# Down projection of a mixture-of-experts layer: upper part of hid against upper and lower weights in one matmul, partial sums added by DVE

## The chip, the core and the metric

The kernel runs on one core of a Trainium2 chip. The core has five engines that work side by side and wait for each other through semaphores: PE (matmuls; "PEld" is its weight load, which overlaps the matmuls), DVE, ACT, POOL and SP, which only issues DMAs here. Matmuls write into eight PSUM banks of 512 float32 columns for each of 128 partitions; DVE and ACT read them from there. The metric is the time of one execution on the device in microseconds. A difference under 0.5% is taken as no change.

## What is computed

A vision transformer layer on 16 images with 37 tokens each (592 tokens, width 192): patch embedding, attention with 12 heads, a layer norm, and a feed-forward layer with 8 experts, of which each token uses the best two. The change touches the end of that feed-forward layer:

```
gu = jnp.minimum(jnp.einsum('bsh,ehf->bsef', hidden_states, Wgu) + bgu, LIMIT)
gate, up = gu[..., :I], jnp.maximum(gu[..., I:], -LIMIT)
activated = (up + 1.0) * gate * jax.nn.sigmoid(gate * ALPHA)
down = jnp.einsum('bsei,eih->bseh', activated, Wd) + bd
sel = jnp.take_along_axis(down, topk_idx[..., None], axis=2)
output = jnp.sum(sel * router_scores[..., None], axis=2)
...
h = _layernorm(h + output)
```

The kernel computes all 8 experts for every token and multiplies the hidden values by the token's share for that expert (zero for six of them), so that one accumulation over all experts gives `output`.

## The kernel before

The tokens lie in five tiles of 128 (the last has 80): part 0 is tiles 0 and 1, part 1 tiles 2 to 4. The 8 x 192 hidden columns are cut into 12 blocks of 128. A **unit** is one part and one block: units 0 to 11 are part 0 (256 tokens), 12 to 23 part 1 (336 tokens). For each unit the engines form this line:

- PE, `gate_up`: ten matmuls, five for gate and five for up. Every float32 factor is split into an upper float32r part and a lower rest, and a product is upper x upper + upper x lower + lower x upper. `gates` on DVE reads both results out of PSUM (tiles `gate`, `up`).
- ACT: `sig` from `gate`. PE, `spreads`: one matmul that spreads the shares over the block's 128 rows; ACT copies it out of its bank (`spread`). POOL: `sig_w` = sig x spread, then `glu` = sig_w x gate. For units 22 and 23 DVE makes `glu`.
- DVE, `hidden`: `hid` = up x glu. ACT, `hidden_hi`: `hid_hi`, the upper part. DVE, `hidden_lo`: `hid_lo` = hid - hid_hi.
- PE, `down`: for each token tile of the part three matmuls of 192 columns into the tile's accumulator `acc(i)`: hid_hi x experts_hi, hid_lo x experts_hi, hid_hi x experts_lo. The 128 (or 80) token columns of hid are the loaded weights, the 192 columns of the down projection are what moves. The first unit of a part also adds the bias `bd` in two matmuls per tile.

All engines run one loop over steps `u` = 0 to 26, in which each handles the units that are due: gate_up of unit u, spread about two units behind, hid four, hid_lo five and down six; three catch-up steps for each of these shorten the lag later on. Steps 15 and 20 hold two downs. In step 24 PE has no gate_up; there it adds the layer's input `h1` of tiles 2 to 4 into the accumulators with a matmul against the identity (line 1226). Tiles 0 and 1 get `h1` on DVE instead (`sum_h1`, line 874, in step 15), which copies them to `y2`.

After the loop DVE finishes the layer norm: `results(0)` for tiles 0 and 1, then `sum_stats(2, 3, 4)` (statistics of each tile, straight out of PSUM, line 887, and their aggregation, line 891), a square root on ACT, and `results(1)`; ACT makes the result of tile 4. SP stores in three DMAs.

Banks: tiles 0, 1 and, after them, 4 accumulate in bank 4, tile 2 in 5, tile 3 in 7. `spreads` writes bank 3, and bank 7 for the odd units 3 to 11. In front of the feed-forward layer bank 7 holds transposed `h1`, which DVE reads at lines 735 and 738 (`h1_rests`).

## Time and profile before

| what | value |
|---|---|
| median of 3 runs | 132.18 us (132.17 to 132.62) |
| the profiled execution: its own time | 132.57 us |
| its span, first to last instruction | 130.8 us |
| PE busy | 115.9 us, 89% |
| DVE busy | 107.2 us, 82% |
| POOL busy | 95.9 us, 73% |
| ACT busy | 68.5 us, 52% |
| mean granted clock of PE | 0.99 of full speed (2.4 GHz) |

The profiled execution is 0.39 us above the median and lies within the range of the runs; 1.8 us of its own time lie outside the span. Times in the rows are microseconds from the start of the span. The feed-forward loop runs from about 61 us to 126 us. A PE row's duration includes the flow through the array, so neighbours overlap: what a matmul costs is the distance from one start to the next.

### The profile page before, as it was taken

The page shows a single profiled execution, that of the slowest core. Times are in us where ns is not written, and L with a number is a line of the kernel's source. Part 1 is how long each engine was busy: PE and PEld are TensorE (multiplying, and loading weights), DVE is VectorE, ACT ScalarE, POOL GpSimd, SP SyncE. Part 2 cuts the span into 40 slices and gives each one's busy share as a digit, 9 for nine tenths or more (in the row PEclk, how much of TensorE's full clock was granted, in tenths as well). Part 3 has the DMA queues.
Part 4 walks back from the last instruction along what each step waited for, and adds up shares of the span by engine and source line. Part 5 has one row for each costly group of instructions (what it writes and reads, how often), then busy time and mean ns, then how long its engine had stood idle before and what let it go on. Part 6 is the DMA issues. An engine that isn't in the chain of part 4 may idle for free.

```text
span 130.8 us, 2798 instructions
## 1 busy us (share of the span) xinstructions
PE 115.9 (89%) x955; PEld 107.1 (82%) x955; DVE 107.2 (82%) x267; ACT 68.5 (52%) x160; POOL 95.9 (73%) x104
## 2 busy tenths in 40 slices
PE   6966599999799999999799997979999999999750
PEld 2465599989689999899698996979999989999640
DVE  5989176979867589779889799999999899697971
ACT  4286036754766636877474554345654454456511
POOL 7499999999999848858057979946578987764100
PEclk9999999999999999999999999999999999999996
DMA  4999900000745541200000000000000000000012
GB/s 91 351 405 328 385 18 0 5 3 6 211 119 136 172 130 23 100 5 0 0 0 0 8 0 0 0 0 0 5 0 0 5 0 5 0 0 0 0 60 79
DMA packets 4160, 8.66 MB, mean 66 GB/s; under 512 B 443, under 2 KB 1419, under 8 KB 4147
## 3 DMA queue, kind: packets, MB, share of 16 engines
q1 hardware_dynamic: 4146, 8.50, 20.2%
q8 instruction: 7, 0.11, 0.4%
q14 instruction: 7, 0.05, 0.1%
HBM read 8.04 MB, written 0.45 MB: 65 GB/s over the span
## 4 chain that ended last, share of the span: by engine, by line
PE 56%; DVE 19%; POOL 9%; issue 7%; DMA 3%; ACT 2%; DVEq 1%; SPq 1%; POOLq 0%
PE bank L1143 17%; PE bank L1186 11%; PE bank L1005 6%; DVE hid_lo L868 5%; PE bank L1042 3%; POOL we_sb L348 3%; DVE hid L859 3%; DMA we_raw<-w_emb 3%; PE bank L1058 3%; PE bank L1083 3%; PE bank L970 2%; PE bank L1069 2%; POOL we_sb L351 2%; POOL we_sb L353 2%; PE bank L1166 2%
## 5 line engine op out<-in xcount | busy, mean ns | idle before, releaser
L422 POOL TENSOR_TENSOR sig_w<-sig,spread 128x256 f32<-128x256 f32 (+1 forms) x24 | 22.9, 953 | 16.0 <-DVE hid L859 6.6
L571 ACT ACTIVATE sig<-gate 128x256 f32<-128x256 f32 (+1 forms) x24 | 10.8, 452 | 21.5 <-DVE gate L836 21.5
L393 POOL TENSOR_TENSOR experts_lo<-stage,experts_hi 128x704 fp32r<-128x704 f32 x12 | 20.1, 1685 | 1.7 <-ACT experts_hi L492 1.6
L429 POOL TENSOR_TENSOR glu<-sig_w,gate 128x256 f32<-128x256 f32 (+1 forms) x22 | 19.7, 894 | 1.7
L1186 PE MATMUL bank<-experts_hi,hid_hi 128*128 128x192 f32 (+1 forms) x60 | 16.6, 277 | 2.7 <-DVE hid_lo L868 2.7
L868 DVE TENSOR_TENSOR hid_lo<-hid,hid_hi 128x256 fp32r<-128x256 f32 (+1 forms) x24 | 17.3, 732 | 0.1
L1186 PE MATMUL bank<-experts_hi,hid_lo 128*128 128x192 f32 (+1 forms) x60 | 16.2, 270 | 0.0
L1186 PE MATMUL bank<-experts_lo,hid_hi 128*128 128x192 f32 (+1 forms) x60 | 16.2, 270 | 0.0
L1143 PE MATMUL bank<-h_ahi,experts_hi 128*128 128x256 f32 (+1 forms) x48 | 15.0, 313 | 0.0
L836 DVE TENSOR_SCALAR gate<-bank,sm 128x256 f32<-128x256 f32 (+1 forms) x24 | 12.4, 518 | 3.0 <-PE bank L1143 2.9
L1143 PE MATMUL bank<-h_alo,experts_hi 128*128 128x256 f32 (+1 forms) x48 | 14.4, 299 | 0.0
L1143 PE MATMUL bank<-h_bst,experts_hi 128*128 128x256 f32 (+1 forms) x48 | 14.4, 299 | 0.0
L1143 PE MATMUL bank<-h_ahi,experts_lo 128*128 128x256 f32 (+1 forms) x48 | 14.3, 299 | 0.0
L1186 PEld LDWEIGHTS bank<-experts_hi,hid_hi 128*128 128x128 f32 (+1 forms) x60 | 11.0, 183 | 4.1 <-DVE hid_lo L868 3.9
L1143 PE MATMUL bank<-h_bst,experts_lo 128*128 128x256 f32 (+1 forms) x48 | 14.3, 298 | 0.0
L562 ACT ACTIVATE hid_hi<-hid 128x256 fp32r<-128x256 f32 (+1 forms) x24 | 10.7, 451 | 6.9 <-DVE hid L859 6.5
L842 DVE TENSOR_SCALAR up<-bank,bu 128x256 f32<-128x256 f32 (+1 forms) x24 | 12.4, 518 | 1.3 <-PE bank L1143 0.8
L859 DVE SCALAR_TENSOR_TENSOR hid<-up,glu 128x256 f32<-128x256 f32 (+1 forms) x24 | 13.2, 560 | 0.3 <-POOL glu L429 0.2
L1186 PEld LDWEIGHTS bank<-experts_lo,hid_hi 128*128 128x128 f32 (+1 forms) x60 | 11.0, 183 | 0.0
L1186 PEld LDWEIGHTS bank<-experts_hi,hid_lo 128*128 128x128 f32 (+1 forms) x60 | 11.0, 183 | 0.0
L582 ACT ACTIVATE spread<-bank 128x256 f32<-128x256 f32 (+1 forms) x24 | 9.6, 401 | 1.1 <-PE bank L1166 1.1
L970 PE MATMUL bank<-x_hi,we_sb 128*128 128x296 f32 x36 | 7.2, 315 | 3.2 <-POOL we_sb L353 3.1
(164 smaller groups left out, 348.3 us busy)
## 6 DMA issues: line engine op xcount, KB each, us to landing
stage<-w_experts SPq DMA_DIRECT2D x12, 352.0 KB, 3.2
x_raw<-x_t SPq DMA_DIRECT2D x6, 296.0 KB, 5.0
we_raw<-w_emb SPq DMA_DIRECT2D x1, 480.0 KB, 4.0
wqk_raw<-w_qk SPq DMA_DIRECT2D x1, 384.0 KB, 6.2
out<-result SPq DMA_DIRECT2D x2, 192.0 KB, 2.0
sm<-small SPq DMA_DIRECT2D x1, 271.5 KB, 6.4
sel_raw<-sel SPq DMA_DIRECT2D x1, 240.0 KB
wv_raw<-w_v SPq DMA_DIRECT2D x1, 192.0 KB, 6.6
```

The lines of the kernel that those rows point to most:

```text
L393: pool.tensor_tensor(experts_lo[:, lot, cols], stage[:, k % STAGES, :], experts_hi[:, lot, cols].bitcast(F32), ALU.subtract).then_inc(spli ...
L422: pool.tensor_tensor(sig_w[:, r, 0:n], sig[:, r, 0:n], spread[:, r, 0:n], ALU.mult)\
L429: pool.tensor_tensor(glu[:, r, 0:n], sig_w[:, r, 0:n], gate[:, u % GU_RING, 0:n], ALU.mult)\
L562: act.activation(hid_hi[:, r, 0:n], hid[:, r, 0:n], ACT.Copy).then_inc(hid_hi_done, 1)
L571: act.activation(sig[:, u % RING, 0:n], gate[:, u % GU_RING, 0:n], ACT.Sigmoid, scale=ALPHA)\
L836: dve.tensor_scalar(gate[:, r, 0:n], bank[GATE_BANK[u % 2]][:, 0:n], sm[:, COL["bg"][0] + t:COL["bg"][0] + t + 1], LIMIT, ALU.add, ALU.min)\
L842: dve.tensor_scalar(up[:, r, 0:n], bank[UP_BANK[u % 2]][:, 0:n], bu1[:, t:t + 1], LIMIT + 1.0, ALU.add, ALU.min).then_inc(up_done, 1)
L859: dve.scalar_tensor_tensor(out=hid[:, r, 0:n], in0=up[:, u % GU_RING, 0:n], scalar=1.0 - LIMIT, in1=glu[:, r, 0:n], op0=ALU.max, op1=ALU.m ...
L868: dve.tensor_tensor(hid_lo[:, r, 0:n], hid[:, r, 0:n], hid_hi[:, r, 0:n].bitcast(F32), ALU.subtract).then_inc(hid_lo_done, 1)
L970: return pe.matmul(bank[b][:, 0:HALF], we_sb[:, c, w], x[:, c % X_RING, half * HALF:(half + 1) * HALF], start=start, stop=stop)
L1143: mm = pe.matmul(ps, wt[:, lot, w], h[:, t0:t0 + n], start=(k == 0), stop=(k == 4))
L1186: mm = pe.matmul(acc(i), h[:, u % RING, cols], wt[:, t // TL, down_weights(t)], start=False, stop=(t == FT - 1 and k == 2), skip_group_che ...
```

## The change

The upper and lower expert weights now lie in one tile `experts`, the bias parts in one tile `bd_sb`. Each token tile has two accumulators side by side in one bank: half 0 (columns 0 to 191) and half 1 (192 to 383). `hid_hi` times [upper, lower] weights is one matmul of 384 columns that fills both halves; `hid_lo` times the upper weights still goes into half 0. The bias is one matmul of 384 columns. The last unit (23) keeps three matmuls of 192 columns, all into half 0, since half 1 has then been read.

Someone must add the halves and `h1`. `sum_h1` (tiles 0, 1) gets a second addition. For tiles 2 to 4 the identity matmuls are gone; `sum_lower` on DVE adds half 1 and `h1` into `y2` after the down of unit 22, and `sum_halves` adds half 0 after unit 23. Statistics and results read `y2`. Five accumulators of 384 columns need whole banks: tiles 0 and 3 take bank 4, 1 and 4 bank 7, 2 bank 5, and `spreads` has only bank 3 left.

```
-        DOWN_BANK = (4, 4, 5, 7, 4)
+        DOWN_BANK = (4, 7, 5, 4, 7)
-            return 7 if 3 <= u < FT and u % 2 else 3
+        SPREAD_BANK = 3
...
             def sum_h1(i):
                 dve.wait_ge(down_ps, tiles_down(FT - 1))
-                dve.tensor_tensor(y2[:, i, :], acc(i), h1[:, i, :], ALU.add).then_inc(y2_done, 1)
+                dve.tensor_tensor(y2[:, i, :], acc(i, 0), h1[:, i, :], ALU.add).then_inc(y2_half, 1)
+                dve.wait_ge(y2_half, i + 1)
+                dve.tensor_tensor(y2[:, i, :], y2[:, i, :], acc(i, 1), ALU.add).then_inc(y2_done, 1)
+            def sum_lower(i):
+                dve.wait_ge(down_ps, tiles_down(UNITS - 2) - (TILES - 1 - i))
+                dve.tensor_tensor(y2[0:rows, i, :], acc(i, 1), h1[0:rows, i, :], ALU.add).then_inc(y2_half, 1)
+            def sum_halves(i):
+                dve.wait_ge(down_ps, tiles_down(UNITS - 1) - (TILES - 1 - i))
+                dve.wait_ge(y2_half, i + 1)
+                dve.tensor_tensor(y2[0:rows, i, :], y2[0:rows, i, :], acc(i, 0), ALU.add).then_inc(y2_done, 1)
...
-                    if i < 2:
-                        dve.wait_ge(y2_done, i + 1)
-                    else:
-                        dve.wait_ge(down_ps, tiles_down(UNITS - 1) - (TILES - 1 - i))
-                    dve.bn_stats(stats[0:rows, i, :], before_norm(i)).then_inc(stats2_done, 1)
+                    if i >= 2:
+                        sum_halves(i)
+                    dve.wait_ge(y2_done, i + 1)
+                    dve.bn_stats(stats[0:rows, i, :], y2[0:rows, i, :]).then_inc(stats2_done, 1)
...
                 for v in due(u, LO):
+                    if v == UNITS - 1:
+                        sum_lower(2)
                     hidden_lo(v)
+                    if v == UNITS - 1:
+                        sum_lower(3)
+                        sum_lower(4)
...
-                if u == 3:
-                    pe.wait_ge(h1_lo_done, 4)
-                before = [v for v in range(u) if spread_bank(v) == spread_bank(u)]
-                if before:
-                    pe.wait_ge(spread_done, before[-1] + 1)
+                if u:
+                    pe.wait_ge(spread_done, u)
...
                     if t == 0:
-                        if i == TILES - 1:
-                            pe.wait_ge(y2_done, 2)
-                        for k, wt in enumerate((bd_hi, bd_lo)):
-                            pe.matmul(acc(i), route_st[:, i * P:i * P + rows], wt[:],
-                                      start=(k == 0 and i != 1), stop=False, skip_group_check=True)
-                    for k, (h, wt) in enumerate(((hid_hi, experts_hi), (hid_lo, experts_hi),
-                                                 (hid_hi, experts_lo))):
-                        mm = pe.matmul(acc(i), h[:, u % RING, cols], wt[:, t // TL, down_weights(t)],
-                                       start=False, stop=(t == FT - 1 and k == 2), skip_group_check=True)
+                        if part == 0 and i == 1:
+                            pe.wait_ge(h1_lo_done, 4)
+                        if part == 1 and i > a:
+                            pe.wait_ge(y2_done, i - a)
+                        pe.matmul(acc_both(i), route_st[:, i * P:i * P + rows], bd_sb[:].rearrange("e s d -> e (s d)"),
+                                  start=True, stop=False, skip_group_check=True)
+                    if u < UNITS - 1:
+                        pe.matmul(acc_both(i).rearrange("t (s d) -> t s d", s=2), hid_hi[:, u % RING, cols],
+                                  experts[:, :, t // TL, down_weights(t)], start=False, stop=False,
+                                  skip_group_check=True)
+                    else:
+                        pe.wait_ge(y2_half, i + 1)
+                        for wt in (experts_hi, experts_lo):
+                            pe.matmul(acc(i, 0), hid_hi[:, u % RING, cols], wt[:, t // TL, down_weights(t)],
+                                      start=False, stop=False, skip_group_check=True)
+                    mm = pe.matmul(acc(i, 0), hid_lo[:, u % RING, cols], experts_hi[:, t // TL, down_weights(t)],
+                                   start=False, stop=(t == FT - 1), skip_group_check=True)
                     mm.then_inc(down_ps, 1)
...
-                if u == UNITS:
-                    for i in range(*PARTS[1]):
-                        rows = LAST if i == TILES - 1 else P
-                        pe.matmul(acc(i), ident[:, 0:rows], h1[:, i, :], start=False, stop=False,
-                                  skip_group_check=True)
```

On DVE, the end of the program before, from the `hid_lo` of units 22 and 23 (one row) to the last statistics:

```order
L868 TENSOR_TENSOR hid_lo<-hid,hid_hi 128x336 [waits down_ps,hid_hi_done] x2
L897 RECIPROCAL rstd<-std 128x2 [waits std2_done]
L907 TENSOR_SCALAR result<-y2,mv,rstd 128x192 [waits rstd2_done]
L907 TENSOR_SCALAR result<-y2,mv,rstd 128x192
L887 BN_STATS stats<-bank5 128x6 [waits down_ps]
L887 BN_STATS stats<-bank7 128x6 [waits down_ps]
L887 BN_STATS stats<-bank4 80x6 [waits down_ps]
```

The same place after the change, from the `hid_lo` of unit 22 on:

```order
L868 TENSOR_TENSOR hid_lo<-hid,hid_hi 128x336 [waits down_ps,hid_hi_done]
L881 TENSOR_TENSOR y2<-bank5,h1 128x192 [waits down_ps]
L868 TENSOR_TENSOR hid_lo<-hid,hid_hi 128x336 [waits down_ps,hid_hi_done]
L881 TENSOR_TENSOR y2<-bank4,h1 128x192 [waits down_ps]
L881 TENSOR_TENSOR y2<-bank7,h1 80x192 [waits down_ps]
L906 RECIPROCAL rstd<-std 128x2 [waits std2_done]
L916 TENSOR_SCALAR result<-y2,mv,rstd 128x192 [waits rstd2_done]
L916 TENSOR_SCALAR result<-y2,mv,rstd 128x192
L887 TENSOR_TENSOR y2<-y2,bank5 128x192 [waits y2_half,down_ps]
L896 BN_STATS stats<-y2 128x6 [waits y2_done]
L887 TENSOR_TENSOR y2<-y2,bank4 128x192 [waits y2_half,down_ps]
L896 BN_STATS stats<-y2 128x6 [waits y2_done]
```

A `sum_lower` now stands between the last two `hid_lo`, two more behind them, and each statistic has a `sum_halves` in front (that of tile 4 follows the rows shown).

On PE, the down of unit 23 before (tiles 2 and 3; tile 4 follows alike):

```order
L1186 MATMUL bank5<-experts_hi,hid_hi 128x192 [waits hid_lo_done]
L1186 MATMUL bank5<-experts_hi,hid_lo 128x192
L1186 MATMUL bank5<-experts_lo,hid_hi 128x192
L1186 MATMUL bank7<-experts_hi,hid_hi 128x192
L1186 MATMUL bank7<-experts_hi,hid_lo 128x192
L1186 MATMUL bank7<-experts_lo,hid_hi 128x192
```

And after: the downs of units 22 (first six rows) and 23 (two tiles of it):

```order
L1195 MATMUL bank5<-experts,hid_hi 128x384 [waits hid_lo_done]
L1203 MATMUL bank5<-experts,hid_lo 128x192
L1195 MATMUL bank4<-experts,hid_hi 128x384
L1203 MATMUL bank4<-experts,hid_lo 128x192
L1195 MATMUL bank7<-experts,hid_hi 80x384
L1203 MATMUL bank7<-experts,hid_lo 80x192
L1201 MATMUL bank5<-experts,hid_hi 128x192 [waits y2_half,hid_lo_done]
L1201 MATMUL bank5<-experts,hid_hi 128x192
L1203 MATMUL bank5<-experts,hid_lo 128x192
L1201 MATMUL bank4<-experts,hid_hi 128x192 [waits y2_half]
L1201 MATMUL bank4<-experts,hid_hi 128x192
L1203 MATMUL bank4<-experts,hid_lo 128x192
```

Three instructions per tile became two, except in the last unit, where each tile waits for its `sum_lower` too.

## Rows read from the trace of the kernel before

**Rows 1.** Page, part 4: the chain that ended last, by engine.
```profile
PE 56%; DVE 19%; POOL 9%; issue 7%; DMA 3%; ACT 2%; DVEq 1%; SPq 1%; POOLq 0%
```
**Rows 2.** Stretches: length, busy us of PE, PEld, DVE, ACT, POOL; clock; DMA.
```profile
78.00:82.00 4.00, 3.22 (x28) 3.01 (x27) 4.00 (x17) 1.92 (x7) 3.65 (x5) 1.00 0.00 0
94.00:98.00 4.00, 4.00 (x32) 4.00 (x32) 4.00 (x9) 2.46 (x6) 2.52 (x4) 1.00 0.00 0
```
**Rows 3.** Chain in order of time: start, length, engine, line, instructions.
```profile
34.83 0.19 PE bank L1037
...
81.04 1.21 PE bank L1143 x10
...
91.16 0.65 PE bank L1186 x6
...
100.33 0.27 PE bank L1186 x3
...
112.95 1.56 PE bank L1143 x10
```
**Rows 4.** Timeline, step 8: start, length, instruction, [idle before <- releaser].
```profile
77.64 0.80 ACT L582 ACTIVATE spread<-bank 128x256 f32<-128x256 f32 x2
...
80.12 0.36 PE L1186 MATMUL bank<-experts_hi,hid_hi 128*128 128x192 f32 x1 [0.78 <-DVE hid_lo L868]
```
**Rows 5.** Timeline of DVE, around `sum_h1` in step 15 and behind it.
```profile
97.80 0.61 DVE L874 TENSOR_TENSOR y<-bank,h 128x192 f32<-128x192 f32 x2
98.33 0.55 DVE L836 TENSOR_SCALAR gate<-bank,sm 128x336 f32<-128x336 f32 x1
...
99.67 0.51 DVE L859 SCALAR_TENSOR_TENSOR hid<-up,glu 128x336 f32<-128x336 f32 x1 [0.16 <-POOL glu L429]
...
101.59 0.57 DVE L836 TENSOR_SCALAR gate<-bank,sm 128x336 f32<-128x336 f32 x1 [0.27 <-PE bank L1143]
102.35 0.57 DVE L842 TENSOR_SCALAR up<-bank,bu 128x336 f32<-128x336 f32 x1 [0.20 <-PE bank L1143]
```
**Rows 6.** Timeline: `hid_lo` of DVE beside POOL's instructions.
```profile
103.03 1.07 POOL L429 TENSOR_TENSOR glu<-sig_w,gate 128x336 f32<-128x336 f32 x1
103.25 1.22 DVE L868 TENSOR_TENSOR hid_lo<-hid,hid_hi 128x336 fp32r<-128x336 f32 x1
...
118.09 0.50 DVE L868 TENSOR_TENSOR hid_lo<-hid,hid_hi 128x336 fp32r<-128x336 f32 x1
118.13 1.23 POOL L422 TENSOR_TENSOR sig_w<-sig,spread 128x336 f32<-128x336 f32 x1 [0.70 <-ACT spread L582]
```
**Rows 7.** Timeline, steps 19 to 23: waits of PE and DVE.
```profile
108.20 0.35 PE L1186 MATMUL bank<-experts_hi,hid_hi 128*128 128x192 f32 x1 [0.44 <-DVE hid_lo L868]
...
113.79 0.57 DVE L836 TENSOR_SCALAR gate<-bank,sm 128x336 f32<-128x336 f32 x1 [0.93 <-PE bank L1143]
...
119.06 0.57 DVE L836 TENSOR_SCALAR gate<-bank,sm 128x336 f32<-128x336 f32 x1 [0.47 <-PE bank L1143]
```
**Rows 8.** Timeline, the end: downs of units 22 and 23, statistics.
```profile
123.24 1.14 DVE L868 TENSOR_TENSOR hid_lo<-hid,hid_hi 128x336 fp32r<-128x336 f32 x2
...
123.36 0.48 ACT L562 ACTIVATE hid_hi<-hid 128x336 fp32r<-128x336 f32 x1 [0.89 <-DVE hid L859]
...
123.80 0.36 PE L1186 MATMUL bank<-experts_hi,hid_hi 128*128 128x192 f32 x1 [0.20 <-DVE hid_lo L868]
...
123.99 0.27 PE L1186 MATMUL bank<-experts_hi,hid_lo 128*128 128x192 f32 x1
...
124.30 0.16 DVE L897 RECIPROCAL rstd<-std 128x2 f32<-128x2 f32 x1
...
124.49 0.67 DVE L907 TENSOR_SCALAR result<-y,mv,rstd 128x192 f32<-128x192 f32 x2
...
125.04 0.27 PE L1186 MATMUL bank<-experts_lo,hid_hi 128*128 128x192 f32 x1
...
125.36 0.97 DVE L887 BATCH_NORM_STATS2 stats<-bank 128x6 f32<-128x192 f32 x3 [0.19 <-PE bank L1186]
```
**Rows 9.** Groups of DVE, 64 to 131 us: count, busy us, mean ns.
```profile
L874 DVE TENSOR_TENSOR y<-bank,h 128x192 f32<-128x192 f32 x2 | 0.6, 342 | 0.0
L887 DVE BATCH_NORM_STATS2 stats<-y 128x6 f32<-128x192 f32 x2 | 0.6, 342 | 0.0
```

More of the change, by code:

```diff
@@ L139, in build_program @@
             wv_raw = sb(early, "wv_raw", [P, 2, D])
-        experts_hi = sb(ctx, "experts_hi", [P, LOTS, LOT], F32R)
-        experts_lo = sb(ctx, "experts_lo", [P, LOTS, LOT], F32R)
+        experts = sb(ctx, "experts", [P, 2, LOTS, LOT], F32R)
+        experts_hi, experts_lo = experts[:, 0], experts[:, 1]
         ctx_t = sb(ctx, "ctx_t", [P, 2, PADDED])
@@ L224, in build_program @@
         hid_hi_done, hid_lo_done, down_ps = sem("hid_hi_done"), sem("hid_lo_done"), sem("down_ps")
-        y2_done, stats2_done, mv2_done, std2_done, rstd2_done, result_done = (
-            sem(n) for n in ("y2_done", "stats2_done", "mv2_done", "std2_done", "rstd2_done", "result_done"))
+        y2_half, y2_done, stats2_done, mv2_done, std2_done, rstd2_done, result_done = (
+            sem(n) for n in ("y2_half", "y2_done", "stats2_done", "mv2_done", "std2_done", "rstd2_done", "result_done"))
         def col(name, rows=P):
@@ L259, in tiles_down, with acc, acc_both @@
             return sum(PARTS[part][1] - PARTS[part][0] for part, _ in units[:u + 1])
-        def acc(i):
+        def acc(i, half):
             rows = LAST if i == TILES - 1 else P
-            j = i if i < 2 else 0
-            return bank[DOWN_BANK[i]][0:rows, j * D:(j + 1) * D]
+            return bank[DOWN_BANK[i]][0:rows, half * D:(half + 1) * D]
+        def acc_both(i):
+            rows = LAST if i == TILES - 1 else P
+            return bank[DOWN_BANK[i]][0:rows, 0:2 * D]
         def expert_weights(t, half):
@@ L474, in _ @@
             act.activation(wr_sb[:, :, 0], router_weights(), ACT.Copy).then_inc(const_hi_done, 1)
-            act.activation(bd_hi[:], col("bd"), ACT.Copy).then_inc(const_hi_done, 1)
+            act.activation(bd_hi, col("bd"), ACT.Copy).then_inc(const_hi_done, 1)
             act.activation(bu1[:], col("bu"), ACT.Copy, bias=1.0).then_inc(bu1_done, 1)
@@ L581, in _ @@
                         act.wait_ge(sigw_done, v - RING + 1)
-                    act.activation(spread[:, v % RING, 0:n], bank[spread_bank(v)][:, 0:n], ACT.Copy)\
+                    act.activation(spread[:, v % RING, 0:n], bank[SPREAD_BANK][:, 0:n], ACT.Copy)\
                         .then_inc(spread_done, 1)
@@ L597, in _ @@
             act.wait_ge(shift2_done, 1)
-            act.activation(result[0:LAST, i, :], acc(i), ACT.Identity, bias=shift2[0:LAST, :],
+            act.activation(result[0:LAST, i, :], y2[0:LAST, i, :], ACT.Identity, bias=shift2[0:LAST, :],
                            scale=rstd[0:LAST, i:i + 1]).then_inc(last_done, 1)
@@ L906, in results @@
                     rows = LAST if i == TILES - 1 else P
-                    dve.tensor_scalar(result[0:rows, i, :], before_norm(i), mv[0:rows, i, 0:1],
+                    dve.tensor_scalar(result[0:rows, i, :], y2[0:rows, i, :], mv[0:rows, i, 0:1],
                                       rstd[0:rows, i:i + 1], ALU.subtract, ALU.mult).then_inc(result_done, 1)
@@ L1160, in spreads @@
                     pe.wait_ge(route_lo_done, part + 1)
-                if u == 3:
-                    pe.wait_ge(h1_lo_done, 4)
-                before = [v for v in range(u) if spread_bank(v) == spread_bank(u)]
-                if before:
-                    pe.wait_ge(spread_done, before[-1] + 1)
-                pe.matmul(bank[spread_bank(u)][:, 0:n], sel_sb[:, t * P:(t + 1) * P], route_st[:, t0:t0 + n],
+                if u:
+                    pe.wait_ge(spread_done, u)
+                pe.matmul(bank[SPREAD_BANK][:, 0:n], sel_sb[:, t * P:(t + 1) * P], route_st[:, t0:t0 + n],
                           start=True, stop=True).then_inc(spread_ps, 1)
```

13 lines of the change are left out of this document (6 added, 7 removed).

## Prediction

> **What bounds the kernel now.** I read the chain of waits first. PE holds 56% of it and DVE 19% [rows 1], so PE time is worth something, but not everywhere. Then the stretches of 4 us. In part 0 of the feed-forward loop DVE is busy all the time and PE is not (78 to 82 us: DVE 4.00, PE 3.22); in part 1 both are full (94 to 98 us: 4.00 and 4.00) [rows 2]. A PE that gets faster gains nothing where PE already waits for DVE, and where both are full only until DVE is what ends last. So I looked in the timeline for DVE's waits for PE, which are what faster downs can shorten: 0.27 and 0.20 us behind unit 16 [rows 5], 0.93 and 0.47 us in steps 21 and 23 [rows 7]. One more thing stretches DVE: `hid_lo` takes 0.50 us alone but 1.22 us when POOL's multiplication began just before it, and ends shortly after POOL's does; where `hid_lo` began first, POOL's took 1.23 us [rows 6]. The two exclude each other, and tens of ns decide who waits.
>
> Last the end of the program. Behind the last `hid_lo` (ends 123.24 + 1.14 = 124.38) DVE has `results(0)` to do while PE runs the last down, and then meets the finished tile 2 at 125.36 after waiting only 0.19 us [rows 8]. DVE and PE are nearly balanced there, so work added to DVE at this place is on the path.
>
> **The matmuls, per tile.** Six matmuls of 192 columns take 0.65 us, 0.108 each; with 80 token columns three take 0.27, 0.09 each [rows 3]. Ten of 256 columns take 1.21 us and ten of 336 take 1.56 [rows 3], so a further column costs (0.156 - 0.121) / 80 = 0.44 ns. I estimate a matmul of 384 columns at 0.156 + 48 x 0.44 ns = 0.177 us. A full tile then costs 0.177 + 0.108 = 0.285 instead of 0.324, 0.04 less; the 80-token tile 0.177 + 0.09 against 0.27, nothing. That is 0.08 us per unit in either part (two full tiles each). Bias: 0.216 to 0.177, 0.04 less for four tiles. All of it: 23 units x 0.08 + 0.16 = 2.0 us of PE time.
>
> The Trainium skill, TensorE: Matmul & The Clock Gate, section Back-to-back issue gap, puts the distance of matmuls at N / 2.4 + 2.5 ns. By it 384 columns would take 162 ns, an estimate, and the four units that count below would save 0.52 instead of 0.4 us; for 336 columns it would be 142 ns where the chain shows 156, so I keep the chain's slope.
>
> **Where the gain arrives.** In part 0 nowhere: DVE is full. From 86 us on PE gets ahead, but DVE is full as well, and then `sum_h1` comes. Before, its two additions cost 98.33 - 97.80 = 0.53 us until the next instruction [rows 5]. Now there are four. Each takes 0.342 [rows 9]; two independent ones start 0.61 - 0.34 = 0.27 apart, and one that needs its predecessor's result starts 0.03 after its end, as the first result does after the reciprocal (124.49 against 124.30 + 0.16) [rows 8]. So 0.37 + 0.27 + 0.37 + 0.27 = 1.28 us, 0.75 more. What covers it are DVE's waits in the next two steps, 0.16 + 0.27 + 0.20 = 0.63 us [rows 5], two of them waits for a PE that is itself earlier now. I take the two as cancelling: no gain and no loss up to step 19. Uncovered it costs up to 0.75; if the saved PE time got through instead, up to 0.8 is won.
>
> At 108.20 PE waits for `hid_lo` again [rows 7]: whatever it was ahead is lost. From there the downs of step 19 (one), 20 (two), 21 and 22 (one each) are on the path, and they end in DVE's waits of 0.93 and 0.47 us for PE, which leave room for it. Five x 0.08 = 0.4 us gained at the gate of unit 23. **Term 1: -0.4 us**, between -1.3 (with the 0.8 and a little more at the end) and +0.75.
>
> **Moves without cost.** One bank for `spreads` makes the second spread of step 8 wait for ACT's copy of the first, which is half of the pair at 77.64 with 0.80 us: about 0.4 us of PE. Right behind it PE waits 0.78 us for DVE [rows 4], so it is hidden; without that cover it costs 0.4. The identity matmuls stood where PE waits for the `hid_lo` of unit 21; taking them out gives nothing back. Statistics from `y2` instead of PSUM: 0.342 [rows 9] against (0.97 + 2 x 0.07) / 3 = 0.37 [rows 8], under 0.1 in all. Nothing of SP's queue moves.
>
> **The end.** Start from the end of unit 22's `hid_lo`, 123.74 (0.50 after 123.24). Before, the last `hid_lo` starts at 123.88, when ACT's `hid_hi` is there (123.36 + 0.48) [rows 8]. Now `sum_lower(2)` stands ahead of it and needs tile 2 of unit 22's down. PE starts that down at 123.80; the first matmul after a wait takes 0.19 to the next instead of 0.11 [rows 8], so the 384-column one about 0.25; the second then starts at 124.05, is through 0.27 later and DVE sees it 0.05 after that (as 125.36 stands to 125.04 + 0.27). So `sum_lower(2)` starts at 124.37, and `hid_lo` 0.27 later at 124.64: **0.76 us late**. What is queued behind is everything: the last down, and all of DVE's rest.
>
> From the start of the last `hid_lo` DVE now has, one behind the other: `hid_lo` 0.42 (to the next start), two `sum_lower` 0.54, the reciprocal 0.19, two results 0.60, and three pairs of `sum_halves` and statistic, each 0.37 + 0.34 - 0.06 = 0.65, with 0.07 for the end of the last: 3.77 us. Before, from 123.88 to the last statistic's end at 125.36 + 0.97 = 126.33 it was 2.45. PE is no longer last: its last down starts at 125.2 and tile 4 is done near 126.4, while DVE comes to it after 127.5. **Term 2: 0.76 + 3.77 - 2.45 = +2.1 us.** What follows (aggregation, root, results, stores) is as before. Bounds: 1.6, if the round trip DVE-PE-DVE is half as long, and 2.5, if each dependent start costs 0.1 instead of 0.03.
>
> **Sum:** 132.57 - 0.4 + 2.1 = 134.27 against the profiled execution; that lies 0.39 above the median of the runs, so 133.9 us.
>
> **Rivals.**
> 1. *All of the PE time is won.* The mutual exclusion makes DVE's fullness partly waiting; a PE that runs ahead could shift phases so that DVE keeps up. For it: a `hid_lo` that wins costs 0.50, not 1.22. Against it: DVE is full in part 0 with PE waiting. Then -2.0 + 2.1, 132.3 us: no slower. It decides from the point where DVE's steps fall under PE's. Two lost races fewer on top (0.72 each) would make it 130.8, faster.
> 2. *Races won or lost.* Two `hid_lo` more that lose to POOL: +1.4, 135.3; two fewer: 132.5.
> 3. *`sum_h1` is not covered:* +0.75, 134.7.
> 4. *The wide matmul is slow.* Its moving operand is two runs far apart in `experts`. If that halves the rate, a full tile costs 0.177 more, three tiles 0.53 a unit in part 1 and PE bounds everything: 12 x 0.35 + 11 x 0.53 = 10 us, 144 us. Against it: the matmul of line 1037 reads 12 repeats of a run of 37 elements for its 444 columns and takes 0.19 us [rows 3], 0.43 ns a column. The Trainium skill, PSUM — Partial Sum Buffer, section Specifications (TRN2), says that any non-contiguous access pattern slows matmuls significantly, beside PSUM's 8-byte lines; on the PSUM side the 384 columns here are contiguous, and that row does not show it for the moving side.
> 5. *The change doesn't do what it says:* DVE's additions hide behind PE at the end. PE would have to end after 127; it has no work for that.
>
> The clock: with the identity matmuls gone PE rests longer near 121 us. The granted clock was 1.00 through a wait of 0.78 us [rows 2, 4]; were it halved for the last downs, only the first tile of unit 22 is on the path, +0.25.
>
> **Chances.** Forecast (133.2 to 134.5): 0.55. Rival 3 or two races lost (134.5 to 135.4): 0.17. Races won, or a shorter round trip (132.5 to 133.2): 0.14. Rival 1: 0.09, of which 0.04 under 131.5. Rival 4: 0.05. For a range that leaves out 2 in 10 at most I take 132.6 to 135.2. A measurement tells 0.5%, 0.66 us, from no change: faster (under 131.52) 0.04, same (to 132.84) 0.12, slower 0.84.
>
> **What would show it.** Right: 384-column starts 0.17 to 0.18 apart; DVE idle 0.5 us or more ahead of `sum_lower(2)`; the last statistic about 3.8 us after the last `hid_lo` starts; the gate of unit 23 about 0.4 us earlier. Wrong: the gate of unit 23 more than 1 us earlier or any later; PE waiting for `spread` copies in step 8 with nothing behind to hide it; DVE waiting for PE in `sum_halves`.

## The result and the profile after

The changed kernel takes 134.77 us in the median of four runs (134.33, 134.39, 135.15 and 137.05) against 132.4 of the kernel before, run beside it (132.17 to 132.73): slower, ratio 1.0161 [1.0133, 1.019]. The run of 137.05 was disturbed; here and below such runs are left out of the ratios. The profiled execution of the changed kernel took 134.33 us, 1.76 more than that of before; its span grew from 130.8 to 132.5 us.

The page first: busy times of the engines and the shares of the chain that ended last.

```profile
PE 114.2 (86%) x887; PEld 103.9 (78%) x887; DVE 109.0 (82%) x275; ACT 68.5 (52%) x160; POOL 95.5 (72%) x104
...
PE 38%; DVE 22%; POOL 19%; issue 11%; DMA 3%; ACT 2%; DVEq 1%; SPq 1%; POOLq 0%; ACTq 0%
```

PE is busy for 1.7 us less (115.9 before), DVE for 1.8 more (107.2). PE's share of the chain fell from the 56% of [rows 1] to 38%. Not all of PE's 1.7 us is the wide matmuls: with three identity matmuls put back as a filler (experiment 5) PE is busy for 115.1 us, so 0.9 of it goes with them. With that filler, narrow against wide matmuls (experiments 6 and 5) is 117.2 against 115.1 us, 2.1 less, which is about the 2.0 that was estimated. The time says that little of it arrived.

The stretches of [rows 2] again (length, then busy us and instructions of PE, PEld, DVE, ACT and POOL, granted clock, DMA), with the one that follows them:

```profile
78.00:82.00 4.00, 3.64 (x28) 3.24 (x27) 4.00 (x17) 2.22 (x7) 3.79 (x5) 1.00 0.00 0
94.00:98.00 4.00, 4.00 (x28) 4.00 (x27) 3.97 (x9) 2.03 (x5) 2.86 (x3) 1.00 0.01 4
98.00:102.00 4.00, 3.52 (x24) 3.22 (x23) 3.07 (x8) 1.68 (x5) 2.82 (x4) 1.00 0.00 0
```

In part 0 DVE is full as before. Behind `sum_h1`, from 98 us on, neither PE (3.52) nor DVE (3.07) is full. The timeline of DVE there, answering to [rows 5] (start, length, instruction, and in brackets the idle time before it and what ended it):

```profile
97.36 0.34 DVE L874 TENSOR_TENSOR y<-bank,h 128x192 f32<-128x192 f32 x1
97.74 0.35 DVE L876 TENSOR_TENSOR y<-y,bank 128x192 f32<-128x192 f32 x1
98.01 0.35 DVE L874 TENSOR_TENSOR y<-bank,h 128x192 f32<-128x192 f32 x1
98.40 0.35 DVE L876 TENSOR_TENSOR y<-y,bank 128x192 f32<-128x192 f32 x1
98.67 0.56 DVE L836 TENSOR_SCALAR gate<-bank,sm 128x336 f32<-128x336 f32 x1
...
101.37 0.57 DVE L836 TENSOR_SCALAR gate<-bank,sm 128x336 f32<-128x336 f32 x1 [0.83 <-PE bank L1157]
...
102.62 0.90 DVE L859 SCALAR_TENSOR_TENSOR hid<-up,glu 128x336 f32<-128x336 f32 x1
103.45 1.22 DVE L868 TENSOR_TENSOR hid_lo<-hid,hid_hi 128x336 fp32r<-128x336 f32 x1
```

`sum_h1` takes 98.67 - 97.36 = 1.31 us, and `gate` of unit 16 stands behind it. ACT makes `sig` from that `gate` first and copies the next `spread` after it:

```profile
99.26 0.48 ACT L571 ACTIVATE sig<-gate 128x336 f32<-128x336 f32 x1 [1.72 <-DVE gate L836]
99.66 0.43 ACT L582 ACTIVATE spread<-bank 128x336 f32<-128x336 f32 x1
```

The copy ends at 100.09. Two engines wait for it. On PE, in the next step:

```profile
100.14 0.42 PE L1177 MATMUL bank<-route_st,sel_sb 128*128 128x336 f32 x1 [0.48 <-ACT spread L582]
```

and on POOL:

```profile
100.22 1.09 POOL L422 TENSOR_TENSOR sig_w<-sig,spread 128x336 f32<-128x336 f32 x1 [1.02 <-DVE hid L859]
101.38 0.91 POOL L429 TENSOR_TENSOR glu<-sig_w,gate 128x336 f32<-128x336 f32 x1
102.25 0.91 POOL L422 TENSOR_TENSOR sig_w<-sig,spread 128x336 f32<-128x336 f32 x1
103.24 1.06 POOL L429 TENSOR_TENSOR glu<-sig_w,gate 128x336 f32<-128x336 f32 x1
104.27 1.16 POOL L422 TENSOR_TENSOR sig_w<-sig,spread 128x336 f32<-128x336 f32 x1
105.51 0.91 POOL L429 TENSOR_TENSOR glu<-sig_w,gate 128x336 f32<-128x336 f32 x1
```

The profile names DVE's `hid` as POOL's releaser, but `sig_w` reads `sig` and `spread`, and starts 0.13 us after the copy's end; before, the copy of 99.30 lasts 0.43, and POOL's row there starts 0.14 after it:

```profile
99.30 0.43 ACT L582 ACTIVATE spread<-bank 128x336 f32<-128x336 f32 x1
```
```profile
99.87 1.08 POOL L422 TENSOR_TENSOR sig_w<-sig,spread 128x336 f32<-128x336 f32 x1 [0.23 <-issue]
...
102.05 0.90 POOL L422 TENSOR_TENSOR sig_w<-sig,spread 128x336 f32<-128x336 f32 x1
...
104.06 1.17 POOL L422 TENSOR_TENSOR sig_w<-sig,spread 128x336 f32<-128x336 f32 x1
```

From here to 106 us POOL has one multiplication behind the other, with no more than 0.08 us between them after the change, before and after alike: I read it as what sets the pace in this stretch. What it starts late it doesn't make good.

The end, answering to [rows 8], on DVE and PE:

```profile
122.88 0.50 DVE L868 TENSOR_TENSOR hid_lo<-hid,hid_hi 128x336 fp32r<-128x336 f32 x1
...
123.00 0.48 ACT L562 ACTIVATE hid_hi<-hid 128x336 fp32r<-128x336 f32 x1 [0.87 <-DVE hid L859]
...
123.72 0.25 PE L1203 MATMUL bank<-experts,hid_lo 128*128 128x192 f32 x1
...
124.01 0.36 DVE L881 TENSOR_TENSOR y<-bank,h 128x192 f32<-128x192 f32 x1 [0.62 <-PE bank L1203]
...
124.29 0.50 DVE L868 TENSOR_TENSOR hid_lo<-hid,hid_hi 128x336 fp32r<-128x336 f32 x1
124.70 0.61 DVE L881 TENSOR_TENSOR y<-bank,h 128x192 f32<-128x192 f32 x2
...
125.77 0.25 PE L1203 MATMUL bank<-experts,hid_lo 128*80 128x192 f32 x1
126.01 0.35 DVE L887 TENSOR_TENSOR y<-y,bank 128x192 f32<-128x192 f32 x1
...
127.68 0.36 DVE L896 BATCH_NORM_STATS2 stats<-y 80x6 f32<-80x192 f32 x1
```

DVE stands idle for 0.62 us ahead of `sum_lower(2)`, which needs a down that has just begun. Then it works without a pause from 124.29 to the end of the last statistic at 127.68 + 0.36 = 128.04, 3.75 us. PE's last matmul starts at 125.77: PE no longer sets the end.

Where the 1.7 us of the span came from is read off one mark per unit, the start of its `gate` on DVE, counted from that of unit 0 (62.51 us before, 62.15 after). "Tail" is the rest of the span after the `gate` of unit 23. Kernels that share the change's code up to the feed-forward loop have their first `gate` anywhere from 62.04 to 62.63 us, so what lies ahead of it is variation from one profile to the next and not of the change.

| kernel | unit 16 | 17 | 18 | 20 | 21 | 23 | tail |
|---|---|---|---|---|---|---|---|
| before | 35.82 | 39.08 | 42.62 | 48.48 | 51.28 | 56.55 | 11.74 |
| the change | 36.52 | 39.22 | 43.18 | 49.02 | 51.50 | 56.57 | 13.78 |
| end without additions (experiment 2) | 36.54 | 39.25 | 43.21 | 49.05 | 51.52 | 56.60 | 11.59 |
| and one addition in `sum_h1` (experiment 3) | 35.73 | 38.65 | 42.53 | 48.37 | 50.84 | 55.92 | 11.55 |
| the change with filler (5) | 36.52 | 39.23 | 43.18 | 49.02 | 51.49 | 56.56 | 13.80 |
| the same with narrow matmuls (6) | 36.68 | 39.39 | 43.34 | 49.21 | 52.01 | 57.26 | 13.86 |
| ACT copies half 1 (8) | 35.82 | 38.88 | 42.62 | 48.46 | 50.95 | 56.13 | 11.73 |

Before against after: the loop ends where it did (+0.02), the tail is 2.04 us longer, and the stretch ahead of the loop was 0.36 shorter. That is 1.70, the difference of the spans. (The spans are given to 0.1 us, so a difference of two tails is known to 0.1; by the own times of the two executions, 1.76 apart, this one is 2.10.) Within the loop +0.70 appears at unit 16, where `sum_h1` is, +0.54 of it is left at unit 20, and by unit 23 the faster downs have won as much.

### The profile page after: what moved, and what is told of

The parts are those of the page before. It is cut to its first block, busy times and chain, and to the rows that moved or that the text cites. A ratio compares the mean times of both kernels' runs of the same rounds, so it can differ in the third digit from the quotient of the medians.

```text
span 132.5 us, 2674 instructions
## 1 busy us (share of the span) xinstructions
PE 114.2 (86%) x887; PEld 103.9 (78%) x887; DVE 109.0 (82%) x275; ACT 68.5 (52%) x160; POOL 95.5 (72%) x104
## 4 chain that ended last, share of the span: by engine, by line
PE 38%; DVE 22%; POOL 19%; issue 11%; DMA 3%; ACT 2%; DVEq 1%; SPq 1%; POOLq 0%; ACTq 0%
PE bank L1157 13%; DVE hid_lo L868 6%; PE bank L1195 5%; DVE hid L859 4%; POOL we_sb L348 3%; PE bank L1072 3%; DMA we_raw<-w_emb 3%; PE bank L1056 3%; PE bank L1097 3%; POOL we_sb L351 2%; PE bank L1083 2%; POOL experts L393 2%; PE bank L1203 2%; POOL wqk_lo L365 2%; DVE up L842 2%
## 5 line engine op out<-in xcount | busy, mean ns | idle before, releaser
L1195 PE MATMUL bank<-experts,hid_hi 128*128 128x384 f32 (+1 forms) x57 | 18.3, 365 | 4.1 <-DVE hid_lo L868 4.1
L1157 PE MATMUL bank<-h_ahi,experts 128*128 128x256 f32 (+1 forms) x96 | 21.6, 306 | 0.0
L393 POOL TENSOR_TENSOR experts<-stage,experts 128x704 fp32r<-128x704 f32 x12 | 20.2, 1688 | 1.7 <-ACT experts L492 1.6
L1157 PE MATMUL bank<-h_bst,experts 128*128 128x256 f32 (+1 forms) x96 | 20.9, 298 | 0.0
L1157 PEld LDWEIGHTS bank<-h_bst,experts 128*128 128x128 f32 x96 | 15.6, 188 | 0.0
L1157 PEld LDWEIGHTS bank<-h_ahi,experts 128*128 128x128 f32 x96 | 15.1, 189 | 0.2
L1195 PEld LDWEIGHTS bank<-experts,hid_hi 128*128 128x128 f32 (+1 forms) x57 | 10.3, 180 | 6.2 <-DVE hid_lo L868 6.0
L1203 PE MATMUL bank<-experts,hid_lo 128*128 128x192 f32 (+1 forms) x60 | 15.1, 252 | 0.0
L1157 PE MATMUL bank<-h_alo,experts 128*128 128x256 f32 (+1 forms) x48 | 14.4, 300 | 0.0
L1203 PEld LDWEIGHTS bank<-experts,hid_lo 128*128 128x128 f32 (+1 forms) x60 | 10.9, 182 | 0.0
```

The lines of the kernel that those rows point to most:

```text
L393: pool.tensor_tensor(experts_lo[:, lot, cols], stage[:, k % STAGES, :], experts_hi[:, lot, cols].bitcast(F32), ALU.subtract).then_inc(spli ...
L1157: mm = pe.matmul(ps, wt[:, lot, w], h[:, t0:t0 + n], start=(k == 0), stop=(k == 4))
L1195: pe.matmul(acc_both(i).rearrange("t (s d) -> t s d", s=2), hid_hi[:, u % RING, cols], experts[:, :, t // TL, down_weights(t)], start=Fals ...
L1203: mm = pe.matmul(acc(i, 0), hid_lo[:, u % RING, cols], experts_hi[:, t // TL, down_weights(t)], start=False, stop=(t == FT - 1), skip_grou ...
```

## The experiments

The theory: DVE's additions at the end cost some 2 us, the second addition of `sum_h1` about cancels what the wide matmuls win. Rivals: the end costs because the order holds up the last `hid_lo` alone; the wide matmuls win nothing; PE's clock, once the identity matmuls are gone, is part of it.

**1. `sum_lower(2)` behind the last `hid_lo`.**

```
                 for v in due(u, LO):
-                    if v == UNITS - 1:
-                        sum_lower(2)
                     hidden_lo(v)
                     if v == UNITS - 1:
+                        sum_lower(2)
                         sum_lower(3)
                         sum_lower(4)
```

> The changed kernel with sum_lower(2) moved behind the last hid_lo, so that DVE no longer waits for PE between the last two hid_lo. Theory (the end is one chain on DVE, with a round trip of 0.62 us idle in it): the last hid_lo starts when ACT's hid_hi is there, about 0.75 us earlier; its own 0.28 us of sum_lower moves behind it, so 0.48 us of time is won: 133.9 us beside 134.4 for the change. Rival (PE's last down becomes the last to end, because its first tile now waits for sum_lower(2)): no gain, 134.4.

Measured: 134.09 us (133.85 to 135.11, six runs), ratio 1.0136 [1.0103, 1.0169]. This lies between the two expectations, and its interval overlaps that of the change, so by itself it doesn't tell them apart (experiment 7 does). It does show that the order is not the larger part of the cost: the kernel stays well above before. But its profiled execution (134.2 us) showed something else. PE's timeline, the starts of the downs of units 21 and 22 and the last tile of the second:

```profile
122.16 0.44 PE L1194 MATMUL bank<-experts,hid_hi 128*128 128x384 f32 x1 [1.63 <-DVE hid_lo L868]
...
123.54 0.44 PE L1194 MATMUL bank<-experts,hid_hi 128*128 128x384 f32 x1 [0.29 <-DVE hid_lo L868]
...
124.19 0.45 PE L1194 MATMUL bank<-experts,hid_hi 128*80 128x384 f32 x1
124.44 0.36 PE L1202 MATMUL bank<-experts,hid_lo 128*80 128x192 f32 x1
```

and the stretches of 1 us there (columns as above):

```profile
124.00:125.00 1.00, 1.00 (x7) 0.79 (x7) 0.91 (x4) 0.00 (x0) 0.00 (x0) 0.63 0.00 0
125.00:126.00 1.00, 1.00 (x7) 1.00 (x7) 0.96 (x5) 0.00 (x0) 0.00 (x0) 0.50 0.00 0
```

The granted clock was 0.63 and then 0.50, the 1.2 GHz level, after PE had rested 1.63 and 0.29 us, and the 384-column matmul of the last tile, during which it fell, took 0.25 us to the next instead of 0.17. In the changed kernel's own profile, with the same 1.63 us of rest, the clock was 1.00 in each of these stretches. So this had to be tested by itself (experiments 5 to 7).

**2. The end without additions.** Downs stay wide; tiles 2 to 4 get `h1` by identity matmuls as before, statistics and results read PSUM. Half 1 of these tiles is left out of the output.

```
-                    if v == UNITS - 1:
-                        sum_lower(2)
                     hidden_lo(v)
-                    if v == UNITS - 1:
-                        sum_lower(3)
-                        sum_lower(4)
...
-                    if i >= 2:
-                        sum_halves(i)
-                    dve.wait_ge(y2_done, i + 1)
-                    dve.bn_stats(stats[0:rows, i, :], y2[0:rows, i, :]).then_inc(stats2_done, 1)
+                    if i < 2:
+                        dve.wait_ge(y2_done, i + 1)
+                    else:
+                        dve.wait_ge(down_ps, tiles_down(UNITS - 1) - (TILES - 1 - i))
+                    dve.bn_stats(stats[0:rows, i, :], before_norm(i)).then_inc(stats2_done, 1)
...
+                if u == UNITS:
+                    for i in range(*PARTS[1]):
+                        rows = LAST if i == TILES - 1 else P
+                        pe.matmul(acc(i, 0), ident[:, 0:rows], h1[:, i, :], start=False, stop=False,
+                                  skip_group_check=True)
```

> The changed kernel without sum_lower and sum_halves: half 1 of tiles 2 to 4 is left out of the output; h1 comes from the identity matmuls again, statistics and results read PSUM as before. Theory (all that the change loses, it loses behind the gate of unit 23): 2.0 us less than the change, 132.4, within 0.3 us of the kernel before. Rival (a part of the loss is in the loop, or in the layout of banks and weights): 133 or more.

Measured: 132.24 us (132.03 to 135.08, 12 runs), ratio 0.9989 [0.9978, 1.0]; as expected, and nothing of the loss is left. On DVE the end has the form of before again:

```profile
122.97 1.14 DVE L868 TENSOR_TENSOR hid_lo<-hid,hid_hi 128x336 fp32r<-128x336 f32 x2
...
124.98 0.97 DVE L900 BATCH_NORM_STATS2 stats<-bank 128x6 f32<-128x192 f32 x3
```

The two `hid_lo` stand together and the statistics end at 125.95. The additions at the end account for the whole net slowdown: 1.0161 / 0.9989 is 1.0172, 2.3 us, and the tails of the two profiles differ by 13.78 - 11.59 = 2.19. (The edit also brings back the identity matmuls; experiment 5 shows that these change nothing that the ratio resolves.)

**3. The wide matmuls alone.** Experiment 2 with one addition per tile in `sum_h1`; half 1 is left out of the output for all tiles.

```
-                dve.tensor_tensor(y2[:, i, :], acc(i, 0), h1[:, i, :], ALU.add).then_inc(y2_half, 1)
-                dve.wait_ge(y2_half, i + 1)
-                dve.tensor_tensor(y2[:, i, :], y2[:, i, :], acc(i, 1), ALU.add).then_inc(y2_done, 1)
+                dve.tensor_tensor(y2[:, i, :], acc(i, 0), h1[:, i, :], ALU.add).then_inc(y2_done, 1)
```

> As the run without the end's additions, and sum_h1 adds half 0 and h1 only: half 1 of no tile gets into the output, so only the wide matmuls are left of the change. Theory (the second addition in sum_h1 costs about 0.55 us through POOL's chain up to the gate of unit 20 and so eats what the wide matmuls gain there): 0.5 us less than the run without the end's additions, 131.9, that is 0.5 below the kernel before. Rival A (the loop is bound by DVE and wide matmuls bring nothing): 132.4, as the kernel before. Rival B (the 2.0 us of PE time all arrive): 130.4.

Measured: 131.66 us (131.44 to 131.96, six runs), ratio 0.9939 [0.9923, 0.9954], a little below what was expected. So the second addition of `sum_h1` costs 0.9989 - 0.9939 = 0.50%, 0.66 us, nearly all of the 0.75 forecast for it; in the table the two kernels are 0.68 us apart from unit 18 to unit 23, so this delay is never made good. The wide matmuls by themselves win 0.61%, 0.8 us. POOL's timeline in this kernel, behind `sum_h1`:

```profile
99.91 1.08 POOL L422 TENSOR_TENSOR sig_w<-sig,spread 128x336 f32<-128x336 f32 x1 [0.23 <-issue]
...
102.09 0.90 POOL L422 TENSOR_TENSOR sig_w<-sig,spread 128x336 f32<-128x336 f32 x1
...
104.09 1.17 POOL L422 TENSOR_TENSOR sig_w<-sig,spread 128x336 f32<-128x336 f32 x1
```

Counted from the first `gate` (62.63 here) the middle row is at 39.46, before at 39.54 and in the change at 40.10: POOL starts as late as `sum_h1` lets it and takes nearly no notice of the faster PE.

**4. Narrow matmuls, all additions.** The matmul of 384 columns cut in two of 192, into the same two halves; the bias likewise.

```
-                        pe.matmul(acc_both(i).rearrange("t (s d) -> t s d", s=2), hid_hi[:, u % RING, cols],
-                                  experts[:, :, t // TL, down_weights(t)], start=False, stop=False,
-                                  skip_group_check=True)
+                        for k, wt in enumerate((experts_hi, experts_lo)):
+                            pe.matmul(acc(i, k), hid_hi[:, u % RING, cols], wt[:, t // TL, down_weights(t)],
+                                      start=False, stop=False, skip_group_check=True)
```

> The changed kernel with each matmul of 384 columns cut into two of 192, into half 0 and half 1: all of the additions, none of the wide matmuls. Theory (the wide matmuls win 0.5 us on the path in steps 19 to 23): 134.9 to 135.0 beside 134.4 for the change. Rival A (they bring nothing on the path): 134.4. Rival B (they bring all 2.0 us, and the additions cost as much more): 136.4.

Measured: 135.55 us (135.22 to 138.3, six runs), ratio 1.0224 [1.0206, 1.0242], 0.6 above what was expected. Its profiled execution, 135.88, had a granted clock of 0.65 in the stretch from 124 to 125 us and 0.50 in the next. The first `sum_lower` waited longer for it than the 0.62 us of the change:

```profile
125.37 0.36 DVE L881 TENSOR_TENSOR y<-bank,h 128x192 f32<-128x192 f32 x1 [1.05 <-PE bank L1204]
```

I formed a theory from it: without the identity matmuls the clock falls at the end, and that costs some tenths of a us in this kernel and in experiment 1. Three more kernels put work of the same size back into PE's rest.

**5. The change with a filler.** The three identity matmuls in their old place, but into the spread bank, where nobody reads them.

```
+                if u == UNITS:
+                    pe.wait_ge(spread_done, UNITS)
+                    for i in range(*PARTS[1]):
+                        rows = LAST if i == TILES - 1 else P
+                        pe.matmul(bank[SPREAD_BANK][0:rows, 0:D], ident[:, 0:rows], h1[:, i, :],
+                                  start=True, stop=True)
```

> The changed kernel with the identity matmuls put back in step 24, as a filler: they write bank 3, which nobody reads, so only PE's rest of 1.63 us ahead of unit 21's down is filled. Theory (in some executions the granted clock falls to half behind that rest, and the downs of units 22 and 23 then take longer): granted clock 1.00 up to the last matmul in the profile, mean clock 0.98 or more, all undisturbed executions within 134.2 to 134.6, ratio to the kernel before 1.014. Rival (the falls have another cause, the filler is idle work): executions from 134.3 to 135.2 as for the change, some with a mean clock under 0.98.

Measured: 134.51 us (134.31 to 134.76, five runs), ratio 1.0151 [1.0133, 1.017]. The rest ahead of the down of unit 21 went from 1.63 to 0.62 us:

```profile
120.44 1.18 PE L1243 MATMUL bank<-h,sm 128*128 128x192 f32 x6
122.25 0.44 PE L1195 MATMUL bank<-experts,hid_hi 128*128 128x384 f32 x1 [0.62 <-DVE hid_lo L868]
```

No execution reached 135 us (one, 134.76, lies above the range expected), and all have a mean clock of 0.982 or more, where one of the change's three had 0.977 (135.15 us). That figure alone doesn't show a fall under the last downs. In the change's profile the clock is 1.00 up to 128 us and 0.50 from 130 on; by that pattern a mean of 0.977 over a span of 133.3 us is some 6 us at 0.50, an estimate that puts the fall near 127 us, behind the last matmuls. What made that execution longer stays open. The ratio is the change's within the intervals: the identity matmuls' absence costs nothing in the usual execution.

**6. Experiment 4 with the filler.** The edits of 4 and 5 together.

> The kernel with narrow matmuls and all additions, with the same filler. Theory (0.5 to 0.6 us of its 135.55 come from a granted clock of 0.5 in the last downs, where DVE waited 1.05 us ahead of sum_lower(2) instead of 0.62): 135.0, so that the wide matmuls are worth 0.6 to 0.7 us on the path. Rival (the clock costs nothing there): 135.5.

Measured: 135.4 us (135.17 to 135.61, five runs), ratio 1.022 [1.0201, 1.0239]. Expected was a drop to 135.0; there is none, so the clock was not what put experiment 4 above its expectation, and my theory falls. In 4's profiled execution alone the tail was longer by 14.44 - 13.86 = 0.58 us, at half the clock; here the first `sum_lower` waits 0.68 us instead of 1.05:

```profile
125.08 0.36 DVE L881 TENSOR_TENSOR y<-bank,h 128x192 f32<-128x192 f32 x1 [0.68 <-PE bank L1204]
```

What put experiment 4 higher is that the wide matmuls are worth more than I had read from units 20 to 23: 1.022 - 1.0151 = 0.69%, 0.9 us, with the filler in both kernels; the gates of unit 23 lie 57.26 - 56.56 = 0.70 us apart, 0.16 of it already at unit 16.

**7. Experiment 1 with the filler.** The edits of 1 and 5 together.

> sum_lower(2) behind the last hid_lo, with the same filler. Theory (the late sum_lower wins 0.48 us; in the run without filler the halved clock held tile 4 of unit 22's down back and took a part of it): 133.9, ratio to the kernel before 1.011. Rival (the round trip is worth no more than the 0.25% that the run without filler showed): 134.1, ratio 1.0136.

Measured: 134.02 us (133.81 to 134.16, four runs), ratio 1.0119 [1.0101, 1.0138]; as expected. Against experiment 5 the later `sum_lower(2)` wins 0.32%, 0.42 us, and the slowest of these runs is below the fastest there (134.31); the tails differ by 13.80 - 13.40 = 0.40. The idle time of 0.62 us doesn't come back whole, since the last `hid_lo` would have waited some 0.14 us of it for ACT's `hid_hi` in any order (the pair takes 1.14 us for 2 x 0.50).

**8. Wide where half 1 can be added without DVE.** From the kernel before: units 12 to 18 use the matmul of 384 columns, and the bias of part 1 too. After the down of unit 18 ACT copies half 1 of the three tiles as float32r, and PE adds it in step 24 with a matmul against a float32r identity, beside those for `h1`. Part 0 and units 19 to 23 are as before; DVE has nothing new.

```
+        CLOSE = 19
...
+                if u == 18:
+                    act.activation(ident_r[:], col("ident"), ACT.Copy).then_inc(ident_r_done, 1)
+                if CLOSE - 1 in due(u, DOWN):
+                    for i in range(*PARTS[1]):
+                        rows = LAST if i == TILES - 1 else P
+                        act.wait_ge(down_ps, tiles_down(CLOSE - 1) - (TILES - 1 - i))
+                        act.activation(lower[0:rows, i - 2, :], acc_both(i)[:, D:2 * D], ACT.Copy)\
+                            .then_inc(lower_done, 1)
...
+                    if part == 1 and u < CLOSE:
+                        pe.matmul(acc_both(i).rearrange("t (s d) -> t s d", s=2), hid_hi[:, u % RING, cols],
+                                  experts[:, :, t // TL, down_weights(t)], start=False, stop=False,
+                                  skip_group_check=True)
+                        terms = ((hid_lo, experts_hi),)
...
+                    pe.wait_ge(ident_r_done, 1)
+                    for i in range(*PARTS[1]):
+                        rows = LAST if i == TILES - 1 else P
+                        pe.matmul(acc(i), ident_r[0:rows, 0:rows], lower[0:rows, i - 2, :], start=False, stop=False,
+                                  skip_group_check=True)
```

> A version that keeps what is good of the change: the kernel before, with wide matmuls for units 12 to 18 alone (part 0 and units 19 to 23 as before). After unit 18's down ACT copies half 1 of tiles 2 to 4 out of PSUM, rounded to float32r, and PE adds it into half 0 in step 24 with a float32r identity matmul, beside the identity matmuls of h1; DVE gets no work. Theory (the downs of steps 19 to 21 shorten what DVE waits for at the gates of units 21 and 23, and ACT has 1 us idle in step 21): 0.3 us below the kernel before, ratio 0.9975. Rival (the additions on PE and the waits for ACT's copies take it back): ratio 1.000 or more.

Measured: 131.89 us (131.72 to 132.25, eight runs) against 132.56 of before, ratio 0.996 [0.9945, 0.9976], a little more than the 0.9975 expected. The interval excludes 1, but 0.4% is under the 0.5% that counts as a change here, so as a win it is small and rests on the profile too. ACT's copies take a moment that it has free, and DVE meets the finished tile 2 with the same idle time of 0.19 us as in [rows 8]:

```profile
115.36 0.74 ACT L607 ACTIVATE lower<-bank 128x192 fp32r<-128x192 f32 x3
```
```profile
124.66 0.96 DVE L903 BATCH_NORM_STATS2 stats<-bank 128x6 f32<-128x192 f32 x3 [0.19 <-PE bank L1214]
```

The gate of unit 23 is 0.42 us earlier than before and the tail is the same (11.73): here, where nothing is put on DVE for it, a part of the PE time saved in the loop arrives.

## Why the prediction came out as it did

The forecast, 133.9 us and slower, has the right sign, and what costs the time is what it named, DVE's end. The time is 134.39 us in the median of the three runs left (134.77 of all four), within the range. One step failed, and part of the agreement is luck. Its steps:

**The matmuls, per tile: right.** PE's timeline of a down, two full tiles and the start of the one of 80:

```profile
119.45 0.34 PE L1195 MATMUL bank<-experts,hid_hi 128*128 128x384 f32 x1
119.62 0.25 PE L1203 MATMUL bank<-experts,hid_lo 128*128 128x192 f32 x1
119.71 0.36 PE L1195 MATMUL bank<-experts,hid_hi 128*128 128x384 f32 x1
119.91 0.25 PE L1203 MATMUL bank<-experts,hid_lo 128*128 128x192 f32 x1
120.00 0.34 PE L1195 MATMUL bank<-experts,hid_hi 128*80 128x384 f32 x1
```

A matmul of 384 columns takes 0.17 or 0.20 us to the next start, one of 192 columns behind it 0.09. A full tile is 0.26 or 0.29, forecast 0.285; before it was 0.324. Rival 4 is out: a moving operand in two runs is not slower. By the formula for an isolated matmul in the Trainium skill, TensorE: Matmul & The Clock Gate, section Back-to-back issue gap, 384 columns take an estimated 162 ns; 0.17 is near that, 0.20 is not. The rule weighed with rival 4, the Trainium skill, PSUM — Partial Sum Buffer, section Specifications (TRN2), that a non-contiguous access pattern slows matmuls significantly, stands there beside PSUM's lines. The output is contiguous here, so no run shows it on that side; a moving operand in two runs was not slowed in these rows.

**Where the gain arrives: this step failed.** The prediction put `sum_h1` at +0.75 and let it cancel with DVE's waits in the next two steps, so that nothing is won or lost up to step 19. The size was right (1.31 us against the forecast 1.28), but the gate of unit 20 came 0.54 us later. The step looked for cover in DVE's own waits (one for POOL, two for PE) and not at the engine that sets the pace behind `sum_h1`, which by the rows is POOL. The late `gate` delays `sig` and the `spread` copy on ACT, POOL's `sig_w` starts 0.71 us late (100.22 - 62.15 against 99.87 - 62.51), the next one 0.56, and the gates of units 18 and 20 are 0.56 and 0.54 late. At the gate of unit 17 DVE's waits for PE seem to cover the delay (+0.14 is left, as forecast), but its `hid` then takes 0.90 us instead of 0.50 beside POOL's late `sig_w` and ends 0.36 behind that one's end, before 0.38 (102.83 + 0.50 against 102.05 + 0.90):

```profile
102.83 0.50 DVE L859 SCALAR_TENSOR_TENSOR hid<-up,glu 128x336 f32<-128x336 f32 x1
```

Experiments 2 and 3 show it: they differ in the second additions alone, and the delay of 0.81 us at the gate of unit 16 is still 0.68 at units 18, 20 and 23. The same holds for what PE is ahead there: in experiment 3 the gate of unit 17 comes 0.43 us earlier than before, that of unit 18 only 0.09. That it is POOL's pace follows from the rows; a kernel with a faster or shorter POOL was not tried. Rival 3, `sum_h1` not covered, came nearer on this: of its 0.75 us, 0.54 were still there at unit 20. POOL's share of the chain, 9% in [rows 1] and 19% after, is the sign of it.

From unit 20 on the step was right in kind and a little small: the downs of steps 19 to 22 (five in its sum; its sentence on 0.52 us says four units) were forecast to win 0.4 at the gate of unit 23, and the difference to before goes from +0.54 to +0.02, a gain of 0.52. **Term 1** is then 0.0 and not -0.4. In the profiled execution this is hidden by the 0.36 us that passed faster ahead of the loop, so the agreement of 134.27 with 134.33 is partly luck. The same 0.36 us make one sign of being right look fulfilled: from the start of the span the gate of unit 23 is 0.34 us earlier, at 118.72 instead of 119.06. Counted from the gate of unit 0 it is 0.02 later, which the prediction named as a sign of being wrong. Of the 2.0 us of PE time 0.8 arrive when nothing is added to DVE (experiment 3), which is why rival 1, all of it, was too much.

**The end: right.** Term 2 was forecast at +2.1 and the tail grew by 2.04, or 2.10 by the own times. The last `hid_lo` starts at 124.29; 0.04 after ACT's `hid_hi` (123.00 + 0.48), as before, would be 123.52, so it is 0.77 late (forecast 0.76). From its start to the end of the last statistic DVE takes 3.75 us (forecast 3.77), and rival 5 is out. Experiment 7 splits the sum: 0.4 of it is the place of `sum_lower(2)`, the rest is DVE's own work.

**Moves without cost: two right, one with a side effect.** The single spread bank makes PE wait in step 8:

```profile
77.73 0.38 PE L1177 MATMUL bank<-route_st,sel_sb 128*128 128x256 f32 x1 [0.30 <-ACT spread L582]
...
79.80 0.44 PE L1195 MATMUL bank<-experts,hid_hi 128*128 128x384 f32 x1 [0.36 <-DVE hid_lo L868]
```

0.30 us where 0.4 was forecast, and the wait behind it fell from the 0.78 of [rows 4] to 0.36: hidden, as said. Statistics from `y2` take 0.36 against 0.37 from PSUM, nothing. Taking the identity matmuls out gives nothing back, as forecast (experiment 5), but lets PE rest for 1.63 us, and in the profiled executions of experiments 1 and 4, without them, the clock was at half under the last downs. The clock paragraph named that and priced it at 0.25, with only the first tile of unit 22 on the path. In experiment 4 against 6 the tail was 0.58 longer: DVE waited 1.05 instead of 0.68 us for that tile, and its next two additions, the second of which needs tile 4 of the same down, took 0.79 instead of 0.61. From the reciprocal behind them to the aggregation both profiles take 2.72 us, so the slow last down cost nothing. So two tiles were on the path and not one. It is not in the medians.

## What to carry to other kernels

Where two engines are balanced, taking time from one by giving work to the other pays only as far as the first sets the end; at this program's tail, where DVE's chain alone set the end, every addition moved there cost its full time. Idle time of the delayed engine is cover only if no other engine passes the delay on: look which one runs without a pause behind that place (here POOL, fed through ACT) before crediting a wait against a cost. And try whether a third engine with free time, here ACT with three copies in the middle of the loop, can do the added work: the same wide matmuls in seven units then gave a ratio of 0.996, a small gain instead of a loss.
